# Turning 24 of 32 normalized row tiles by DMA transposes instead of TensorE transposes and ScalarE copies

## The chip, the cores and the metric

The kernel runs on one Trainium2 chip, on all 8 of its cores. The batch has four sequences of 4096 rows; two cores share a sequence, and each makes the output of 2048 of its rows. Nothing is exchanged between cores: both cores of a pair compute keys and values of all 4096 rows. The metric is the device time in microseconds of the slowest core.

## The reference, cut to what matters

One block of attention and feed-forward, in parallel, on the normalized input. In sizes: 4 x 4096 rows, width 1024, 16 heads (each with two score maps of depth 32 and a value of depth 64), hidden width 4096.

```python
xn = _layernorm(x, axis=-1)                       # mean and variance of each row
q = (xn @ Wq.T) * 32 ** -0.5; k = xn @ Wk.T; v = xn @ Wv.T
aw = softmax(q k^T)                               # 32 maps
aw = aw[:, :, 0] - lam * aw[:, :, 1]              # 16 differences of two maps
attn = (aw @ v) * rsqrt(mean(.^2) + 1e-5) * g * (1 - LAMBDA_INIT)
h = silu(xn @ w1.T * s1) * (xn @ w2.T * s2)
h = gelu(h @ h1.T * s); h = gelu(h @ h2.T * s)
out = x + attn @ Wo.T + (h @ w3.T) * s3
```

## The kernel before

The program of each engine is written out by hand, in order, with semaphores between the engines. It has three stages.

The first stage, to which the change belongs, takes the 4096 rows as 32 row tiles of 128 x 1024. A tile j goes this way: SyncE loads it (`load_x`, L856) into one of four buffers `xt`; VectorE takes its statistics (`stats_dve`, L1352 to L1355); ScalarE makes one over the deviation by a logarithm and an exponential (`rstd_act`, L1225 and L1227); VectorE writes the normalized tile in bf16 into one of three buffers `xnb` (`norm_dve`, L1364); TensorE turns it in eight 128 x 128 transposes into one of two PSUM tiles `ptr` (`turn_pe`, L1002); ScalarE copies these out of PSUM (`turn_act`, L1236) to their place in a block. A block is four turned tiles: blocks 0 to 3 are the core's own rows and stay in `xn_own`; blocks 4 to 7 go through the two buffers `xoth`, so that block 6 writes over block 4, and block 7 over block 5.

From the turned blocks TensorE makes the projections (L1162). A group is eight matmuls into one of four PSUM tiles `ppj`. There are 160 groups in five phases. Phase 0 has 96: first 32 value groups, two for each of the sixteen own tiles, then 64 key and query groups. Phases 1 to 4 take blocks 4 to 7, each with 8 key groups (which need all four tiles of the block) and then 8 value groups. VectorE casts a value group to the staging buffer (L1393), ScalarE scales a key or query group there (L1256), VectorE squares it (L1402), TensorE sums the squares (L1018). When a block's values, keys or queries are complete, SyncE stores them to DRAM (L946, L961). A group i may start when group i-4 has been taken out of `ppj`.

The tiles are woven into these groups. Four are turned ahead. After a group for which `turn_after` holds, each engine does its part for the next tile, counted by `turned`: TensorE turns tile `turned`, ScalarE copies it and makes the deviation of tile `turned + 2`, VectorE normalizes tile `turned + 1` and takes the statistics of `turned + 2`, SyncE loads `turned + 3`. In the value part of phase 0 this is so after every second group (tiles 4 to 15), then after groups 40, 53, 66 and 79 (tiles 16 to 19), and in phases 1 to 3 after groups 1, 5, 9 and 13 of the phase (tiles 20 to 31). The order on an engine is the order written: what stands behind a wait on VectorE or SyncE waits too. `load_x` waits for the normalization four tiles back, as it reuses its buffer.

GpSimd's queue fetches weights, with a cast from f32 to bf16: 2 x 1 MB each for values, keys and queries early on, one of the next stage's at once, the others as buffers come free.

The second stage makes the first hidden layer (L1198), beginning with a weight that is already there. The third weaves attention and the feed-forward by an order that a planner in the program fixes ahead of the run (L1042, L1052, L1110, L1127 and others). The change touches neither.

Of the kernel before, what the change touches and what calls it, by code (L numbers as in the profile page):

```python
# [41 lines left out]
NE, NWB, AVB = 6, 5, 4  # L42
H1, H2, W3 = "h1", "h2", "w3"
FULL, ROWS, COLS = 0, 1, 2


class Plan:
# [387 lines left out]
def build():  # L435
# [26 lines left out]
    def sem(n):  # L462
        return stack.enter_context(nc.semaphore(n))
# [103 lines left out]
    s_norm = sem("s_norm")  # L567
    s_turn = sem("s_turn")
    s_tcopy = sem("s_tcopy")
    s_proj = sem("s_proj")  # L570
    s_vcopy = sem("s_vcopy")
    s_kqcopy = sem("s_kqcopy")
# [277 lines left out]
    def load_x(sp, j):  # L850
# [4 lines left out]
            sp.wait_ge(s_norm, j - 3)  # L855
        sp.dma_start(xt[slot], x_d[128 * j:128 * (j + 1), :]).then_inc(s_xt[slot], 16)  # L856

    def wait_scratch(e):
        for slot in range(3):
            e.wait_ge(s_stg[slot], stored[slot])  # L860
# [70 lines left out]
    def sync_program(sp):  # L931
        for j in range(3):
            load_x(sp, j)
        turned = 0
        while turned < 4:
            load_x(sp, turned + 3)
            turned += 1
        for ph in range(NPH):
            for n, (b, kind, a, dh) in enumerate(phases[ph]):
                i = proj_at[ph] + n + 1  # L940
                if i == end_of[(b, kind)]:
                    st = stage_of[(b, kind)]
                    slot, _ = ring(st, 3)
                    if kind == "v":
                        sp.wait_ge(s_vcopy, n_vcopy[i])
                        sp.dma_start(v_s[:, :, 256 * b:256 * (b + 1)].rearrange("h p c -> p h c"),  # L946
                                     stg[slot].rearrange("p (h c) -> p h c", h=16)).then_inc(
                                         s_stg[slot], 16)
                    else:
                        sp.wait_ge(s_kqcopy, n_kqcopy[i])  # L950
                        for e in range(2):
                            src = stg[slot][64 * e:64 * (e + 1), :].rearrange(
                                "p (g t) -> p g t", g=8)
                            if kind == "k":
                                dst = k_s.rearrange("(g e) p t -> e p g t", e=2)[e][
                                    64 * (b % 2):64 * (b % 2 + 1), :,
                                    512 * (b // 2):512 * (b // 2 + 1)]
                            else:
                                dst = q_s.rearrange("(g e) p t -> e p g t", e=2)[e][
                                    :, :, 512 * b:512 * (b + 1)]  # L960
                            sp.dma_start(dst, src).then_inc(s_stg[slot], 16)  # L961
                if turn_after(ph, n) and turned < 32:
                    load_x(sp, turned + 3)
                    turned += 1
        wait_scratch(sp)
        load_q(sp, 0)
        load_k(sp, 0)
        load_v(sp, 0)
        load_k(sp, 1)
        load_v(sp, 1)  # L970
        load_q(sp, 1)
        for ot in range(32):
            slot, _ = ring(ot, 3)
            sp.wait_ge(s_gate, 2 * ot + 2)
            sp.dma_start(a_s[:, :, 512 * ot:512 * (ot + 1)].rearrange("c p t -> p c t"),
                         astg[slot].rearrange("p (c t) -> p c t", c=3)).then_inc(s_as[slot], 16)
        sp.wait_ge(s_up, 128)
        sp.wait_ge(s_silu, 64)
        wait_a_stores(sp)
        sp.dma_start(w3sb, w3s_d).then_inc(s_cdma[3], 16)  # L980
        for _, step, args in sync_order():
            step(sp, *args)
        for fs in range(2):
            sp.wait_ge(s_ft[fs], 16 * len([k for k in range(len(rows)) if k % 2 == fs]))
# [5 lines left out]


    def turn_pe(pe, j):
        if j >= 32:
            return
        pt = ptr[j % 2]
        pe.wait_ge(s_norm, j + 1)
        if j == 0:
            pe.wait_ge(s_const, 2)
        if j >= 2:
            pe.wait_ge(s_tcopy, j - 1)  # L1000
        for c in range(8):
            t = pe.transpose(pt[:, 128 * c:128 * (c + 1)], xnb[j % 3][:, 128 * c:128 * (c + 1)],  # L1002
                             identb)
        t.then_inc(s_turn, 1)
# [127 lines left out]
    def tensor_program(pe):  # L1132
# [3 lines left out]
        for ph in range(NPH):  # L1136
            for n, (b, kind, a, dh) in enumerate(phases[ph]):
                blk = block(b).rearrange("p (c t) -> p c t", c=8)
                i = proj_at[ph] + n
                pp = ppj[i % 4]  # L1140
                if i >= 4:
                    pe.wait_ge(s_vcopy, n_vcopy[i - 3])
                    pe.wait_ge(s_kqcopy, n_kqcopy[i - 3])
                pe.wait_ge(s_tcopy, 4 * b + (a + 1 if kind == "v" else 4))
                if b == 0 and kind == "v" and a == 0:
                    pe.wait_ge(s_w[dh], 16)
                elif b == 0 and kind == "k" and a % 4 == 0:
                    pe.wait_ge(s_w[2 + a // 4], 16)
                elif b == 0 and kind == "q" and a % 4 == 0:
                    pe.wait_ge(s_wq[a // 4], 16)  # L1150
                for ic in range(8):
                    if kind == "v":
                        lhs = blk[:, ic, 128 * a:128 * (a + 1)]
                        rhs = wbuf[dh][:, 512 * ic:512 * (ic + 1)]
                    else:
                        o = 512 * ic + 128 * (a % 4)
                        if kind == "k":
                            lhs = wbuf[2 + a // 4][:, o:o + 128]
                        else:
                            lhs = bufX[:, 4096 * (a // 4) + o:4096 * (a // 4) + o + 128]  # L1160
                        rhs = blk[:, ic, :]
                    t = pe.matmul(pp, lhs, rhs, start=(ic == 0), stop=(ic == 7))  # L1162
                t.then_inc(s_proj, 1)
                if stat_at[i]:
                    stat_pe(pe, stat_at[i])
                if turn_after(ph, n):
                    turn_pe(pe, turned)
                    turned += 1
        for ot in range(32):
            slot, landed = ring(4 + ot // 2, 5)  # L1170
            if ot % 2 == 0:
                pe.wait_ge(s_w[slot], landed)
            for at in range(2):
                hf = 1 - at
                if ot == 0 and at == 1:
                    pe.wait_ge(s_diag, 1)
                    pe.wait_ge(s_max, len(max_no))
                    pe.wait_ge(s_const, 14)
                    pe.matmul(pstat[0][:, 0:128], ones_f, diag_f, start=True, stop=True).then_inc(
                        s_biasp, 1)  # L1180
                for which in range(2):
                    pp = pM[2 * hf + which]
                    if ot:
                        if which == 0:
                            pe.wait_ge(s_silu, 2 * ot + at - 1)
                        else:
                            pe.wait_ge(s_gate, 2 * ot + at - 1)
                    elif at == 0:
                        pe.wait_ge(s_tcopy, 32)
                        pe.wait_ge(s_vcopy, n_vcopy[NPROJ])  # L1190
                        pe.wait_ge(s_kqcopy, n_kqcopy[NPROJ])
                    elif which == 0:
                        pe.wait_ge(s_bias, 1)
                    for ic in range(8):
                        o = 2048 * (ot % 2) + 1024 * which + 128 * ic
                        for cc in range(2):
                            x0 = 4096 * (2 * hf + cc) + 512 * ic
                            t = pe.matmul(pp[:, 512 * cc:512 * (cc + 1)], wbuf[slot][:, o:o + 128],  # L1198
                                          xn_own[:, x0:x0 + 512], start=(ic == 0), stop=(ic == 7))
                    t.then_inc(s_up, 1)  # L1200
# [26 lines left out]
        act.activation(st[:, 15:16], st[:, 14:15], AF.Exp, scale=-0.5).then_inc(s_rstd, 1)  # L1227

    def turn_act(act, j):
        if j >= 32:  # L1230
            return
        b, tt = divmod(j, 4)
        act.wait_ge(s_turn, j + 1)
        if b >= 6:
            act.wait_ge(s_proj, max(end_of[(b - 2, "k")], end_of[(b - 2, "v")]))
        act.activation(  # L1236
            block(b).rearrange("p (c t) -> p c t", c=8)[:, :, 128 * tt:128 * (tt + 1)],
            ptr[j % 2].rearrange("p (c t) -> p c t", c=8), AF.Copy).then_inc(s_tcopy, 1)
# [118 lines left out]
    def norm_dve(dve, j):  # L1357
# [1 line left out]
            return  # L1359
        st = lnst[j % 4]  # L1360
        dve.wait_ge(s_rstd, j + 1)
        if j >= 3:
            dve.wait_ge(s_turn, j - 2)
        dve.tensor_scalar(xnb[j % 3], xt[j % 4], st[:, 12:13], st[:, 15:16], OP.subtract,  # L1364
                          OP.mult).then_inc(s_norm, 1)

# [244 lines left out]
```

## Time and profile before

| | us |
|---|---|
| time, median of 3 runs | 3879.59 (3878.79 to 3879.87) |
| profiled execution, first to last instruction of the slowest core | 3878.9 |
| the eight cores in it | 3859.0 to 3878.9 |
| first stage, up to the first matmul of the second | 361.9 |
| second stage, up to the first of the third | 444.8 |

The profile's own time is its span; the runs' times are taken around the program, and the median stands 0.7 above the span. "PE" is TensorE's matmul row, "PEld" its weight loads, DVE VectorE, ACT ScalarE, SP SyncE; a name with q is the engine's sequencer. In the rows below, a time at the front is a start in us from the span's first instruction, the number after it how long the work took, and in square brackets stands how long the engine sat idle before it and what ended that. L and a number is a line of the kernel.

### The profile page before, as it was taken

The page shows a single profiled execution, that of the slowest core. Times are in us where ns is not written, and L with a number is a line of the kernel's source. Part 1 is how long each engine was busy: PE and PEld are TensorE (multiplying, and loading weights), DVE is VectorE, ACT ScalarE, POOL GpSimd, SP SyncE. Part 2 cuts the span into 40 slices and gives each one's busy share as a digit, 9 for nine tenths or more (in the row PEclk, how much of TensorE's full clock was granted, in tenths as well). Part 3 has the DMA queues.
Part 4 walks back from the last instruction along what each step waited for, and adds up shares of the span by engine and source line. Part 5 has one row for each costly group of instructions (what it writes and reads, how often), then busy time and mean ns, then how long its engine had stood idle before and what let it go on. Part 6 is the DMA issues. An engine that isn't in the chain of part 4 may idle for free.

```text
span 3878.9 us, 62175 instructions; the slowest of 8 cores (3859.0 to 3878.9 us)
## 1 busy us (share of the span) xinstructions
PE 3776.8 (97%) x21634; PEld 1512.0 (39%) x21634; DVE 2797.7 (72%) x1912; ACT 2705.8 (70%) x2687; POOL 176.7 (5%) x347
## 2 busy tenths in 40 slices
PE   5999999999999999999999998999999989999999
PEld 2444444433333333333333333333333333333333
DVE  4443111158888888888888897888888978888882
ACT  1332111158888888788888886888888868888881
POOL 0000000000000000000000000000000000000000
PEclk8999999999999999999999999999999989999999
DMA  8345455366666656886666568776765568666655
GB/s 183 101 107 110 104 103 107 70 124 127 130 129 126 126 132 180 167 163 130 126 128 129 127 182 173 132 130 131 132 127 132 173 146 158 126 129 129 127 124 166
DMA packets 162300, 518.49 MB, mean 134 GB/s; under 512 B 15408, under 2 KB 64560, under 8 KB 121040
## 3 DMA queue, kind: packets, MB, share of 16 engines
q0 software_dynamic: 46272, 341.99, 48.2%
q1 hardware_dynamic: 115728, 172.53, 15.2%
q8 instruction: 185, 3.03, 0.3%
q14 instruction: 115, 0.94, 0.1%
HBM read 772.41 MB, written 58.72 MB: 214 GB/s over the span
## 4 chain that ended last, share of the span: by engine, by line
PE 91%; DMA 4%; DVE 2%; issue 1%; ACT 1%; SPq 0%; DVEq 0%; ACTq 0%; POOLq 0%
PE psF L1042 47%; PE psV L1127 11%; PE pM L1198 11%; PE psM L1110 8%; PE ppj L1162 6%; PE psF L1052 4%; DMA xt<-x 2%; DVE acc L1476 1%; DMA wb<-h1m 1%; PE psF L1069 1%; PE psF L1081 1%; DMA vb<-v_scr 1%; ACT e L1304 1%; DVE accb L1480 0%; DMA wb<-w_b 0%
## 5 line engine op out<-in xcount | busy, mean ns | idle before, releaser
L1476 DVE TENSOR_TENSOR acc<-acc,e 128x2048 f32<-128x2048 f32 x832 | 1904.5, 2289 | 127.3 <-ACT e L1309 72.4
L1304 ACT ACTIVATE e<-psM,biasb 128x1536 bf16<-128x1536 f32 x1024 | 1576.1, 1539 | 428.0 <-PE psL L1110 221.2
L1042 PE MATMUL psF<-xn_own,wb 128*128 128x512 bf16 x4096 | 974.5, 381 | 12.1 <-DMA wb<-h1m 12.1
L1042 PE MATMUL psF<-bufX,wb 128*128 128x512 bf16 x4096 | 969.9, 381 | 8.5 <-DMA wb<-h1m 8.5
L1042 PEld LDWEIGHTS psF<-xn_own,wb 128*128 128x128 bf16 x4096 | 362.4, 98 | 501.8 <-issue 133.6
L1042 PEld LDWEIGHTS psF<-bufX,wb 128*128 128x128 bf16 x4096 | 363.6, 98 | 497.4 <-issue 125.4
L1127 PE MATMUL psV<-e,vb 128*64 128x512 bf16 x4096 | 492.5, 383 | 3.9 <-DMA vb<-v_scr 3.9
L1198 PE MATMUL pM<-xn_own,wb 128*128 128x512 bf16 x2048 | 442.3, 379 | 1.6 <-DVE stg L1393 1.1
L1110 PE MATMUL psM<-qb,kb 32*128 32x512 bf16 x3072 | 401.4, 385 | 11.9 <-ACT e L1304 8.6
L1309 ACT ACTIVATE e<-psR,biasb 128x512 bf16<-128x512 f32 x512 | 347.9, 679 | 0.1
L1309 ACT ACTIVATE e<-psL,biasb 128x512 bf16<-128x512 f32 x512 | 347.7, 679 | 0.1
L1273 ACT ACTIVATE t0b<-pM,scl 128x1024 f32<-128x1024 f32 x64 | 71.2, 1113 | 359.7 <-PE pM L1198 359.7
L1127 PEld LDWEIGHTS psV<-e,vb 128*64 128x64 bf16 x4096 | 211.5, 110 | 262.2 <-issue 105.8
L1198 PEld LDWEIGHTS pM<-xn_own,wb 128*128 128x128 bf16 x2048 | 200.2, 98 | 243.4 <-issue 2.2
L1512 DVE TENSOR_SCALAR gst<-psF,scl 128x512 f32<-128x512 f32 x256 | 191.3, 747 | 129.7 <-PE psF L1042 127.9
L1110 PEld LDWEIGHTS psM<-qb,kb 32*128 32x128 bf16 x3072 | 99.9, 90 | 442.7 <-issue 442.7
L1110 PE MATMUL psR<-qb,kb 32*128 32x512 bf16 x512 | 197.6, 386 | 0.0
L1110 PE MATMUL psL<-qb,kb 32*128 32x512 bf16 x512 | 197.4, 386 | 0.0
L1474 DVE TENSOR_TENSOR acc<-e 128x2048 f32<-128x2048 bf16 x64 | 146.5, 2289 | 39.8 <-ACT e L1309 39.2
L1441 DVE SCALAR_TENSOR_TENSOR astg<-pM,scl,t0b 128x1024 bf16<-128x1024 f32 x32 | 41.1, 1284 | 174.6 <-PE pM L1198 172.4
L1480 DVE TENSOR_TENSOR accb<-acc,e 128x2048 bf16<-128x2048 f32 x64 | 146.5, 2289 | 13.2 <-ACT e L1309 7.0
L1444 DVE SCALAR_TENSOR_TENSOR bufX<-pM,scl,t0b 128x512 bf16<-128x512 f32 x32 | 24.0, 751 | 174.8 <-PE pM L1198 174.8
(107 smaller groups left out, 2109.1 us busy)
## 6 DMA issues: line engine op xcount, KB each, us to landing
wb<-h1m POOLq DMA_DIRECT2D x128, 1024.0 KB, 9.5
wb<-h2m POOLq DMA_DIRECT2D x128, 1024.0 KB, 8.8
kb<-k_scr SPq DMA_DIRECT2D x128, 256.0 KB, 5.0
vb<-v_scr SPq DMA_DIRECT2D x128, 256.0 KB, 5.5
wb<-w_b POOLq DMA_DIRECT2D x32, 1024.0 KB, 6.5
xt<-x SPq DMA_DIRECT2D x32, 512.0 KB, 8.6
wb<-w12m POOLq DMA_DIRECT2D x16, 1024.0 KB, 11.6
a_scr<-astg SPq DMA_DIRECT2D x32, 384.0 KB, 9.3
```

The lines of the kernel that those rows point to most:

```text
L1042: t = pe.matmul(pf, wbuf[slot][:, 128 * n:128 * (n + 1)], src_of(kind, c)[:, 512 * n:512 * (n + 1)], start=(n == 0), stop=(n == 31))
L1052: t = pe.matmul(pf, src_of(kind, c)[:, 512 * n + 128 * tt:512 * n + 128 * (tt + 1)], wbuf[slot][:, 512 * (n % 8):512 * (n % 8 + 1)], start ...
L1110: t = pe.matmul(ps, kb[32 * k:32 * (k + 1), o:o + 128], qb[32 * k:32 * (k + 1), :], start=True, stop=True, tile_position=(32 * k, 0))
L1127: t = pe.matmul(psV[64 * m:64 * (m + 1), :], vb[:, o:o + 64], ee[:, e0:e0 + 512], start=(j == 0 and par == 0), stop=(j == PU - 1 and par = ...
L1162: t = pe.matmul(pp, lhs, rhs, start=(ic == 0), stop=(ic == 7))
L1198: t = pe.matmul(pp[:, 512 * cc:512 * (cc + 1)], wbuf[slot][:, o:o + 128], xn_own[:, x0:x0 + 512], start=(ic == 0), stop=(ic == 7))
L1304: act.activation(eb[i % NE][:, 0:1536], psM, AF.Exp, bias=biasb[:, h:h + 1]).then_inc(s_exp, 1)
L1309: act.activation(eb[i % NE][:, 1536:2048], psR if i % 2 == 0 else psL, AF.Exp, bias=biasb[:, h:h + 1]).then_inc(s_exp, 1)
L1474: dve.tensor_add(acc, eb[(i - 1) % NE], ee).then_inc(s_add, 1)
L1476: dve.tensor_add(acc, acc, ee).then_inc(s_add, 1)
L1480: dve.tensor_add(accb, acc, ee).then_inc(s_add, 1)
L1512: dve.tensor_scalar(gst[m % 3][:, o:o + 512], pf, ssc[:, a:a + 1], None, OP.mult).then_inc(s_evict, 1)
```

## The change

Tiles 0 to 7 are turned as before. From tile 8 on, SyncE issues a transposing DMA from the normalized tile in SBUF straight to its place in the block, with three semaphores in turn (`s_tdma`). It is issued one tile earlier than TensorE's turn was: at the place where TensorE turned tile j, SyncE now issues tile j + 1, right behind the load of tile j + 3. (Tiles 24 and 28, which write over a block that an earlier phase still reads, are held back to their own place, and the wait for that phase moves from ScalarE to SyncE.) Before the issue SyncE waits for the normalization. VectorE's normalization, which reuses `xnb` of three tiles back, waits for that tile's DMA instead of for TensorE. A projection group waits for the DMAs of its tiles: value groups for one, the first key group of a block for all four.

```diff
+PE_TURNS = 8
+    s_tdma = sems("s_tdma", 3)
+    def turned_by_dma(j):
+        return j % 3, 16 * len(range(PE_TURNS + (j - PE_TURNS) % 3, j + 1, 3))
+    def turn_ahead(j):
+        def held(k):
+            return k % 4 == 0 and k >= 24
+        first = j if j == PE_TURNS - 1 or held(j) else j + 1
+        return range(first, j + 1 if held(j + 1) else j + 2)
+    def wait_turned(e, j):
+        if j < PE_TURNS:
+            e.wait_ge(s_tcopy, j + 1)
+        else:
+            slot, landed = turned_by_dma(j)
+            e.wait_ge(s_tdma[slot], landed)
+    def turn_sp(sp, j):
+        if not PE_TURNS <= j < 32:
+            return
+        b, tt = divmod(j, 4)
+        sp.wait_ge(s_norm, j + 1)
+        if b >= 6:
+            sp.wait_ge(s_proj, max(end_of[(b - 2, "k")], end_of[(b - 2, "v")]))
+        sp.dma_start_transpose(
+            out=block(b).rearrange("p (c t) -> p c t", c=8)[:, :, 128 * tt:128 * (tt + 1)],
+            in_=xnb[j % 3]).then_inc(s_tdma[j % 3], 16)
@@ sync_program
                     load_x(sp, turned + 3)
+                    for j in turn_ahead(turned):
+                        turn_sp(sp, j)
@@ turn_pe, and turn_act likewise
-        if j >= 32:
+        if j >= PE_TURNS:
             return
@@ tensor_program
-                pe.wait_ge(s_tcopy, 4 * b + (a + 1 if kind == "v" else 4))
+                for j in [4 * b + a] if kind == "v" else range(4 * b, 4 * b + 4) if a == 0 else []:
+                    wait_turned(pe, j)
@@ turn_act
-        if b >= 6:
-            act.wait_ge(s_proj, max(end_of[(b - 2, "k")], end_of[(b - 2, "v")]))
@@ norm_dve
-        if j >= 3:
+        if 3 <= j < PE_TURNS + 3:
             dve.wait_ge(s_turn, j - 2)
+        elif j >= 3:
+            slot, landed = turned_by_dma(j - 3)
+            dve.wait_ge(s_tdma[slot], landed)
```

## Rows read from the trace of the kernel before

**Rows 1.** The page: busy time of each engine, and the chain that ended last.
```profile
PE 3776.8 (97%) x21634; PEld 1512.0 (39%) x21634; DVE 2797.7 (72%) x1912; ACT 2705.8 (70%) x2687; POOL 176.7 (5%) x347
PE 91%; DMA 4%; DVE 2%; issue 1%; ACT 1%; SPq 0%; DVEq 0%; ACTq 0%; POOLq 0%
```

**Rows 2.** Stretches: length, busy (instructions) by engine, PE clock, DMA share, GB/s.
```profile
47.00:79.00 32.00, 11.86 (x72) 5.95 (x72) 9.76 (x19) 3.87 (x9) 1.25 (x3) 0.78 1.00 188
79.00:105.00 26.00, 22.16 (x123) 11.02 (x124) 19.07 (x35) 8.11 (x17) 0.00 (x0) 0.88 0.49 137
119.10:355.00 235.90, 233.30 (x1223) 105.22 (x1222) 97.51 (x194) 76.79 (x140) 0.00 (x0) 1.00 0.40 101
```

**Rows 3.** The chain in order of time: start, us, what; around tile 10.
```profile
81.63 5.39 PE ppj L1162 x16
87.02 0.45 PE ptr L1002 x8
...
101.55 3.45 PE ppj L1162 x16
...
105.45 24.17 PE ppj L1162 x112
```

**Rows 4.** Who TensorE waited for, 0 to 355 us: total, times, longest.
```profile
PE ptr L1002 <- DVE xnb L1364: 49.5, 8, 20.4
PE ppj L1162 <- ACT xoth L1236: 1.8, 2, 0.9
PE pstat L1018 <- DVE sqb L1402: 0.8, 1, 0.8
```

**Rows 5.** Timeline of VectorE around its two waits for loads.
```profile
76.86 0.69 DVE L1352 BATCH_NORM_STATS2 lnst<-xt 128x6 f32<-128x512 f32 x1 [21.93 <-DMA xt<-x]
...
78.38 1.26 DVE L1393 CAST stg<-ppj 128x512 bf16<-128x512 f32 x2
79.56 0.80 DVE L1364 TENSOR_SCALAR xnb<-xt,lnst 128x1024 bf16<-128x1024 f32 x1
...
97.19 0.69 DVE L1352 BATCH_NORM_STATS2 lnst<-xt 128x6 f32<-128x512 f32 x1 [4.76 <-DMA xt<-x]
...
98.71 1.26 DVE L1393 CAST stg<-ppj 128x512 bf16<-128x512 f32 x2
```

**Rows 6.** Timeline of SyncE's issues.
```profile
51.35 17.03 SPq L856 DMA_DIRECT2D xt<-x  x1
...
88.35 1.17 SPq L856 DMA_DIRECT2D xt<-x  x1
...
256.40 1.24 SPq L961 DMA_DIRECT2D k_scr<-stg  x2
257.74 4.40 SPq L856 DMA_DIRECT2D xt<-x  x2
270.59 0.38 SPq L946 DMA_DIRECT2D v_scr<-stg  x1
271.06 3.21 SPq L856 DMA_DIRECT2D xt<-x  x2
...
301.90 0.38 SPq L946 DMA_DIRECT2D v_scr<-stg  x1
```

**Rows 7.** The page's DMA issues: count, KB each, us from issue to landing.
```profile
kb<-k_scr SPq DMA_DIRECT2D x128, 256.0 KB, 5.0
...
xt<-x SPq DMA_DIRECT2D x32, 512.0 KB, 8.6
...
out<-ft SPq DMA_DIRECT2D x32, 256.0 KB, 2.9
```

**Rows 8.** DMA of 240 to 262 us: packets, MB, share of 16 engines.
```profile
q1 hardware_dynamic: 2245, 3.00, 55.8%
```

**Rows 9.** The chain in order of time, phase 2: a load, and the statistics after it.
```profile
289.11 8.44 DMA xt<-x
...
298.65 0.60 DVE lnst L1352
```

More of the change, by code:

```diff
@@ L1188, in tensor_program @@
                     elif at == 0:
-                        pe.wait_ge(s_tcopy, 32)
+                        pe.wait_ge(s_tcopy, PE_TURNS)
                         pe.wait_ge(s_vcopy, n_vcopy[NPROJ])
@@ L1229, in turn_act @@
     def turn_act(act, j):
-        if j >= 32:
+        if j >= PE_TURNS:
             return
```

## Prediction

> **What bounds the kernel now.** I began with the page's first and fourth parts [rows 1]: TensorE is busy 97% of the span, and the chain that ended last runs through it for 91%. So work taken off TensorE's row, where it is the last to be ready, comes off the time. Next I cut the first stage into stretches [rows 2], since an average says nothing of it. From 119 to 355 us TensorE is busy 233.3 of 235.9 us and the DMA engines 0.40: there it alone is the bound. Before that it isn't: from 47 to 79 us it is busy 11.9 of 32 us, the DMA share is 1.00, and VectorE waits 21.9 us for the load of tile 10 [rows 5]. TensorE's own waits [rows 4] say the same: 49.5 us for normalized tiles, nearly all before 101 us, but only 1.8 and 0.8 us for ScalarE's copies and VectorE's squares. So there are two regimes: up to the end of phase 0's value groups (119.3 us: eight groups of 1.73 after 105.45 [rows 3]) what ends last is mostly a load's landing, and from there on it is TensorE's queue. The later stages are untouched and wait for the first; whatever it gains shifts them.
>
> **What the change takes off TensorE.** In the chain, the eight transposes of a tile take 0.45 us [rows 3] where the clock is at full. Tiles 16 to 31 lie in the regime bound by TensorE: 16 x 0.45 = 7.2 us. The two waits for a turned tile's copy go with the copies, 1.8 us, since a DMA issued six groups ahead (below) has landed. The 0.8 us wait for a square stood behind a ScalarE that was held up by one of these copies; I take it as gone. Sum from tile 16 on: 9.8 us. The 24 copies that ScalarE loses lie on no chain otherwise and bring nothing more.
>
> **The value groups of phase 0, step by step.** Groups there are numbered 0 to 31, two take 3.45 us [rows 3]. Nothing changes before the wait for tile 10: VectorE is stuck in that tile's statistics until 76.86 [rows 5], with group 10 not yet cast, so TensorE cannot start group 14 with or without its transposes. Now it starts at 81.63, after tile 10's normalization and turn. Without these it waits only for group 10's cast, the first of the pair that starts at 78.38: 79.1 us, 2.5 earlier. The slow start stays: PE's clock was 0.78 of full in the mean of that stretch [rows 2], between its levels of 1.2 and 2.4 GHz, and after the gap 16 matmuls took 5.39 instead of 3.45 us. Eight groups (14 to 21) then end at 79.1 + 1.9 + 8 x 1.73 = 94.9.
>
> The next wait is that for tile 14's load. SyncE issued it at 88.35 and it landed for 97.19 [rows 5, 6], 8.8 us later; behind it stood group 18's cast and so group 22, at 101.55. What comes ahead of the issue now: the transpose of tile 10 (its normalization ends at 79.56 + 0.80, 80.4 [rows 5]), the load of 13 (some 1.0 us of issue), the transpose of 11 (normalized a round of 3.45 later, 83.9), and the store of block 1, whose last cast comes at 85.2 instead of 87. With a price T of SyncE's time for a transpose of 2 us (below) this makes 82.4, 83.4, 85.9, 86.3: tile 14's load goes out 2.0 us earlier. I add 1.0 us to its landing for the transposes' bytes ahead of it: 96.1. Group 18's cast ends about 2.2 us after, at 98.3, and group 22 starts then; ten groups bring the end to 98.3 + 17.3 = 115.6, against 119.3 now: 3.7 us. The last transpose, tile 15's, is issued at about 102.5 and is wanted at 112. Tiles 8 and 9 are issued when SyncE comes free of the 17.03 us in which tile 10's load was stuck [rows 6], at 68.4, and wanted at 84.5. Load 13, which now stands behind the wait for tile 10's normalization, goes out at 82.4 and lands 8.6 us after [rows 7], at 91. Group 16's cast comes behind it at 93; TensorE has groups up to 19 without it, to 91.4, and then ends 20 and 21 at 96.6, still before 98.3: no cost.
>
> **The price of a transpose.** No row shows one. It moves 256 KB from SBUF to SBUF. Rows of this size on the same queue land after 2.9 us (stores to the output) to 5.0 (loads of keys) [rows 7]. Below, SyncE's time is that of its shortest issue, 0.4 us. Above: from 240 to 262 us the queue's 2245 packets of 1.3 KB took 16 x 22 x 0.558 / 2245 = 87 ns each on an engine [rows 8]. By bytes 256 KB are then 1.1 us; cut into the 1,024 row pieces of 128 columns that eight 128 x 128 turns consist of, 64 an engine, they are 5.6 us. I take 2 us on SyncE and 4 to land, nearer to the rows of equal size; the x loads of twice the size take 2.2 us a piece of SyncE when other descriptors are in the way [rows 6]. The ends stay for the range.
>
> A page speaks to this from both sides. "DMA: Bandwidth & Descriptors" of the Trainium skill (Latency and other measured facts) gives transposes 261 GB/s; by that a tile moves in 1.0 us and the sum stays as it is. "VectorE: DVE Perf Modes" (The three transpose paths) gives 1309 ns for one 128 x 128 by DMA against 390 ns by TensorE and advises TensorE where PSUM will do; eight in a row would be 10.5 us, which is the first rival's case. No run here shows either yet.
>
> **The new waits.** On SyncE: it waits for a normalization at each turn, with the next load and store behind it. In phases 1 to 3 a phase lasts 301.90 - 270.59 = 31.3 us [rows 6], 28.6 without the transposes and the wait. SyncE's issues in it are four loads, 4.40 + 3.21, two key stores, 1.24, and one value store, 0.38: 9.2 us; four transposes at 2 make 17.2, which fits. The tightest load there lands at 297.55 for statistics at 298.65 [rows 9]: 1.1 us of slack; it is issued ahead of its turn's transpose and only 0.45 us of PE's time before it goes. On VectorE: a normalization waits for the transpose of three tiles back, issued two turns ago, 7 us at the least. On TensorE: a value group comes eight groups (13.8 us) after its tile's issue, a block's first key group six (10.4 us) after the last tile's. All are covered at 4 us; the first to fail is the value part of phase 0, from T = 3 to 4 on.
>
> **Sum.** 9.8 + 3.7 = 13.5 us off the profiled span of 3878.9, 3865.4; the median stands 0.7 above the span: 3866. With all waits of the value part gone it would be 94.9 + 17.3 = 112.2, 3.4 us better; with T = 4 the part gains about nothing. Likeliest case: 3861 to 3871.
>
> **Rivals.**
> 1. *SyncE's queue becomes the bound, slower.* If a transpose holds the queue some 10 us, tiles 10 to 15 go out one behind the other from 80.4: 6 x (10 + 1.1) + 0.4 = 67, then 2 to land and two groups, 153 us against 115.6, +37. In phases 1 to 3 SyncE needs 4 x 10 + 9.2 = 49.2 us against 28.6, three times +20.6. With the -13.5: +86, 3965. It decides from (28.6 - 9.2) / 4 = 4.8 us a transpose; at 6 us it is 13 + 3 x 4.6 - 13.5: +13, 3893. For it: the small pieces, and a load on this very queue that held SyncE 17.03 us [rows 6]. Against: that one stood behind weight fetches at a DMA share of 1.00, and from 119 us on the share is 0.40 [rows 2].
> 2. *Loads come late, no change.* At T of 4 to 4.8 load 14 leaves at 92 and lands at 102, group 22 starts near 104.5 and the part ends at 122, 2.7 later than now; loads in later phases lose their 1.1 us of slack now and then. Of the 9.8 us about 5 are left: 3875. For it: tile 14 is already late by 4.76 us [rows 5]. Against: it needs twice my T.
> 3. *The gain is given back later.* The second stage starts on a weight long there and the third is TensorE's; no mechanism in the rows. 3879.
> 4. *More than forecast:* the value part loses its waits altogether and T is near its lower end: 3862 or less.
>
> **Chances.** The forecast 57%, rival 1 20%, rival 2 12%, rival 3 4%, rival 4 7%. About 0.2%, 8 us, is what a measurement of this kernel can tell from no change. Faster by more: the forecast, rival 4 and a little of 2, 65%. Within: most of 2 and 3, 15%. Slower: rival 1, 20%. The range reaches from 3859, below the forecast's own end by what rival 4 brings, to 3895, rival 1 at just over 6 us; what is left out is its worse part and the tail of rival 4.
>
> **What would show it.** Right: the chain from 119 us on holds no ptr and the groups between two squares sums follow each other 0.45 us closer; second stage starts at about 348 instead of 361.9; transposes on SyncE's row near 2 us; VectorE's second wait for xt shorter than 4.76. Wrong: TensorE or VectorE waiting on a DMA from xnb in phases 1 to 3 (rival 1), SyncE's issues above 4.8 us; waits for xt after 100 us (rival 2); a second stage that starts 13 us earlier with the end unmoved (rival 3). The prediction fails as a whole if a transpose costs SyncE or the rings more than 4.8 us.

## The result, and the profile after

The changed kernel takes 3868.5 us (median of 8 runs, 3866.8 at the lowest); the ratio to the kernel before, run beside it, is 0.9962, with a 95% interval of 0.9950 to 0.9973: 0.38% faster. Forecast were 3866 us and, by 3866 / 3879.6, 0.9965. Executions in which one die ran at a lower granted clock are left out of the ratios, and cores that did so in a profiled execution are left out of the means of its rows. The three times of before that stand ahead of the prediction (3878.8 to 3879.9) are at the lower end of the six that count, 3878.8 to 3889.6; so the ratio is not 3868.5 / 3879.6 = 0.9971. The change took off 11.1 us by the two medians and 14.7 by the ratio, where 13.5 were forecast.

The page of the changed kernel, to be read against [rows 1] and [rows 7]:

```profile
PE 3722.1 (96%) x21055; PEld 1502.5 (39%) x21442; DVE 2798.3 (72%) x1912; ACT 2685.5 (69%) x2663; POOL 177.4 (5%) x347
DMA packets 187643, 524.76 MB, mean 136 GB/s; under 512 B 40752, under 2 KB 89904, under 8 KB 146384
q1 hardware_dynamic: 141072, 178.83, 16.1%
```

TensorE's weight loads are 192 fewer, 24 tiles of eight; its matmul row lacks some records here (21055 for 21442), so its busy time isn't compared. ScalarE is 20.3 us less busy. The page of before has 162300 packets and 518.49 MB, and its queue q1 a share of 15.2%; the spans are 3866.6 us here and 3878.9 before. So a transposing DMA is 25343 / 24 = 1056 packets and 0.26 MB: nearly all of them the 1,024 row pieces of 256 B that the prediction named. Its share of the engines: 16.1% of 3866.6 less 15.2% of 3878.9, over 24, is 1.4 us (1.2 to 1.5 by rounding). This is an estimate: it takes the queue's other transfers to cost the same in both.

What SyncE issued on core 3, the core whose rows stand ahead of the prediction (start, us, what), and under it the tile view of the transposes of that core with the time from issue to landing:

```profile
50.46 17.14 SPq L858 DMA_DIRECT2D xt<-x  x1
67.69 2.99 SPq L887 DMA_TRANSPOSE xn_own<-xnb  x1
...
77.52 1.22 SPq L887 DMA_TRANSPOSE xn_own<-xnb  x1
...
83.88 0.38 SPq L979 DMA_DIRECT2D v_scr<-stg  x1
84.35 3.04 SPq L858 DMA_DIRECT2D xt<-x  x1
...
L887 SPq DMA_TRANSPOSE xoth<-xnb x16: 1217/2167/3067, 105.2 to 306.7; - x16
L887 SPq DMA_TRANSPOSE xn_own<-xnb x8: 1222/1434/2993, 67.7 to 98.8; - x8
...
DMA to landing us min/median/max: 3.1/4.8/8.2
```

A transpose holds SyncE 1.2 us at the least and 2.2 in the median of the sixteen later ones, and lands after 4.8; I had put 2 and 4. The timelines of VectorE and TensorE on the same core answer [rows 5] and [rows 3]:

```profile
73.95 0.69 DVE L1386 BATCH_NORM_STATS2 lnst<-xt 128x6 f32<-128x512 f32 x1 [19.21 <-DMA xt<-x]
91.82 0.69 DVE L1386 BATCH_NORM_STATS2 lnst<-xt 128x6 f32<-128x512 f32 x1 [3.84 <-DMA xt<-x]
...
76.52 16.84 PE L1198 MATMUL ppj<-wb,xn_own 128*128 128x512 bf16 x64 [16.39 <-DVE stg L1430]
94.43 17.44 PE L1198 MATMUL ppj<-wb,xn_own 128*128 128x512 bf16 x80 [1.07 <-DVE stg L1430]
```

A group is eight matmuls, so TensorE now runs 8 groups in one piece from the wait for tile 10, with no turn between them, and 10 after the wait for tile 14; what it waits for is a cast behind a load, not a normalization.

Three marks cut the span of every core: VectorE's wait for tile 10 ends, the first key group starts (value groups over), the second stage starts. The first is read from VectorE's timeline (73.95 above), the others are the first starts in the tile views of `ppj` and `pM`; for core 3 after these are 111.7 and 344.8:

```profile
L1198 PE MATMUL ppj<-xn_own,wb x256: 379/379/390, 111.7 to 214.3; 128*128 128x512 bf16 x128
L1234 PE MATMUL pM<-xn_own,wb x2048: 376/379/379, 344.8 to 787.6; 128*128 128x512 bf16 x187
```

| mean of 8 cores, us (range) | before | after | gain |
|---|---|---|---|
| tile 10 has landed | 74.6 | 73.3 | 1.3 |
| from there to the end of the value groups | 40.8 (39.2 to 42.2) | 39.0 (37.1 to 41.4) | 1.8 |
| from there to the second stage | 242.9 (242.8 to 242.9) | 233.1 (233.1 to 233.2) | 9.7 |
| from there to the end | 3511.3 | 3511.8 | -0.5 |
| second stage starts | 358.3 | 345.4 | 12.8 |

The gains are taken before rounding. Later at most 0.5 us is given back. The part after the value groups gained what was forecast to a tenth of a us on every core; the value groups gained less in the mean than on core 3. The 1.3 us by which tile 10 landed earlier are luck and not the change: nothing of the change comes before it, and in the other profiled executions in which nothing moves that load its mean over the cores lies anywhere from 72.5 to 76.0.

### The profile page after: what moved, and what is told of

The parts are those of the page before. It is cut to its first block, busy times and chain, and to the rows that moved or that the text cites. A ratio compares the mean times of both kernels' runs of the same rounds, so it can differ in the third digit from the quotient of the medians.

```text
span 3866.6 us, 61308 instructions; the slowest of 8 cores (3843.6 to 3866.6 us)
## 1 busy us (share of the span) xinstructions
PE 3722.1 (96%) x21055; PEld 1502.5 (39%) x21442; DVE 2798.3 (72%) x1912; ACT 2685.5 (69%) x2663; POOL 177.4 (5%) x347
## 3 DMA queue, kind: packets, MB, share of 16 engines
q1 hardware_dynamic: 141072, 178.83, 16.1%
## 4 chain that ended last, share of the span: by engine, by line
PE 88%; DMA 5%; DVE 3%; issue 3%; ACT 1%; DVEq 0%; ACTq 0%; SPq 0%; POOLq 0%
PE psF L1077 44%; PE pM L1234 11%; PE psV L1162 11%; PE psM L1145 8%; PE ppj L1198 6%; PE psF L1087 4%; DMA xt<-x 2%; DVE acc L1513 2%; DMA wb<-h1m 1%; PE psF L1104 1%; PE psF L1116 1%; DMA vb<-v_scr 1%; ACT e L1338 1%; DVE accb L1517 0%; DMA wb<-w_b 0%
## 5 line engine op out<-in xcount | busy, mean ns | idle before, releaser
L1077 PE MATMUL psF<-xn_own,wb 128*128 128x512 bf16 x3953 | 949.6, 381 | 26.7 <-issue 13.2
L1077 PE MATMUL psF<-bufX,wb 128*128 128x512 bf16 x3965 | 945.3, 380 | 26.6 <-issue 15.6
L1307 ACT ACTIVATE t0b<-pM,scl 128x1024 f32<-128x1024 f32 x64 | 71.3, 1114 | 359.6 <-PE pM L1234 359.6
```

The lines of the kernel that those rows point to most:

```text
L1077: t = pe.matmul(pf, wbuf[slot][:, 128 * n:128 * (n + 1)], src_of(kind, c)[:, 512 * n:512 * (n + 1)], start=(n == 0), stop=(n == 31))
```

## Experiments

For each run "value groups" (of phase 0) is the mean time from the first wait's end to their end, and "rest of the stage" the mean from there to the second stage.

**1. One half of the change at a time.** TensorE turns up to tile 15:

```diff
-PE_TURNS = 8
+PE_TURNS = 16
```

> DMA turns only for tiles 16 to 31; tiles 8 to 15 by TensorE and ScalarE as before. Theory A (the gain is TensorE's time: 16 x 0.45 us for the last sixteen tiles plus 2.6 us of waits behind ScalarE's copies, and apart from it a few us in phase 0's value groups): the value groups end where they ended before, the second stage starts 9.8 us earlier than before (mean of the cores 358.3, so 348.5), the time is 3870. Rival B (what the change gives comes from the value groups, where loads are late, and the later tiles were covered anyway): the second stage starts at 354 or later and the time is 3876 or more.

Ratio to before 0.9973 (0.9961 to 0.9986). On cores 4 to 7 the rest of the stage is 233.1 to 233.4, as after. DMA turns for tiles 8 to 15 only, the others by TensorE with their old waits:

```diff
-PE_TURNS = 8
+DMA_TILES = range(8, 16)
...
-        if not PE_TURNS <= j < 32:
+        if j not in DMA_TILES:
```

> DMA turns only for tiles 8 to 15; tiles 16 to 31 by TensorE and ScalarE as before. Theory A: the value groups end 3 to 5 us earlier, nothing else changes, second stage at about 354.5 in the mean of the cores, time 3876. Rival B: most of the gain, second stage at 349 or earlier, time 3870.

Ratio 0.9992 (0.9982 to 1.0002); rest of the stage 243.1 in the mean, 243.1 to 243.2 by core. The later sixteen tiles carry the gain; the value groups' share can't be told from nothing in the time. That is theory A, but its absolute figures missed: the second stage starts at 355.0 in the first run (cores 4 to 7) and at 359.6 in the second, and 355.0 is what rival B had named. The value groups end later on this chip, and the times of before beside these runs, 3885 to 3896, are longer as well; what puts rival B out is the rest of the stage, 233.1 against 243.1, and the ratios. Within the value groups the two runs differ: 44.6 in the first (cores 4 to 7), 40.5 in the second. But the first does there what before does, and before took 40.8 in its profile, so 3.8 of these 4.1 us can come from the chip or the execution. What DMA turns are worth in the value groups is not settled by this pair.

**2. TensorE's half and ScalarE's half put back beside the DMA.** In the first run VectorE's normalization also waits, as before the change, for the turn of three tiles back.

```diff
+            pe.wait_ge(s_norm, j + 1)           # tiles 8 to 31
+            for c in range(8):
+                t = pe.transpose(ptr[j % 2][:, 128 * c:128 * (c + 1)], ...)
```

> The changed kernel with TensorE's eight transposes of each tile from 8 to 31 put back beside the DMA, into PSUM that nobody reads: they wait for the normalization as before, no copy follows. Theory A: this gives back TensorE's 0.45 us a tile and the wait for the normalization in the value groups: 7.2 + 3.7 us, second stage at about 356 in the mean of the cores (345.4 in the changed kernel), time 3879 less 2. Rival C (what counted was ScalarE's copies, which held up its scaling of the key groups): nothing is given back, second stage at 346.

```diff
+            act.activation(tscr..., ptr[j % 2]..., AF.Copy)     # tiles 8 to 31
```

> The changed kernel with ScalarE's copy of each tile from 8 to 31 put back beside the DMA, out of PSUM that stays as it was, into a place that nobody reads; no transposes. Theory A: a copy of 1.0 us delays at most one square and its sum: 0 to 0.8 us, second stage at 345.4 to 346.2 in the mean of the cores. Rival C: the copies' share comes back, 3 us or more, second stage at 348.5 or later.

The same two rows on core 3, first with TensorE's turns, then with ScalarE's copies:

```profile
L1206 PE MATMUL ppj<-xn_own,wb x256: 379/379/390, 119.3 to 223.4; 128*128 128x512 bf16 x128
L1242 PE MATMUL pM<-xn_own,wb x2048: 376/379/379, 359.3 to 802.1; 128*128 128x512 bf16 x187
```

```profile
L1199 PE MATMUL ppj<-xn_own,wb x256: 379/379/390, 109.6 to 213.1; 128*128 128x512 bf16 x128
L1235 PE MATMUL pM<-xn_own,wb x2048: 376/379/379, 344.3 to 787.1; 128*128 128x512 bf16 x187
```

240.0 and 234.7 us for the rest of the stage, against 233.1 (0.1 either way on all cores). TensorE's time is thus 6.8 of the 9.7 us, 0.43 a tile for sixteen; the copies' mere occupation of ScalarE is 1.6, more than the 0.8 I gave it. The last 1.3 are what is left over if the parts add up, and the wait for the turned tile's copy is what is left to explain them; no run puts that wait back alone. Ratios 0.9989 (0.9977 to 1.0002) and 0.9968 (0.9954 to 0.9981). Rival C has the smaller part. Its mark for the second run was met, 348.7 against "348.5 or later", but of the 3.3 us over the 345.4 of after 1.4 are tile 10's landing and 0.3 the value groups; 1.6 of the 9.7 us come back by the copies. The first run's value groups take 41.8, 2.8 more than after.

**3. The price doubled and tripled.** Each transpose again, into space that nobody reads, with the semaphore's count raised to match:

```diff
+        for n in range(1):                       # range(2) in the second run
+            sp.dma_start_transpose(out=tscr[n][j % 3]..., in_=xnb[j % 3]).then_inc(
+                s_tdma[j % 3], 16)
```

> The changed kernel with each transposing DMA issued a second time, into space that nobody reads, and waited for with the first: the price of a transpose is doubled. A transpose takes SyncE 1.2 us at least and 2.1 in the middle, so 4 us for two. The bound of 4.8 us a tile (theory A: SyncE's issues of four loads, the stores and four turns have to fit in a phase's 28.4 us) is not reached: from the end of the value groups to the second stage it stays at 233.1 us, or up to 1 us more; the value groups end 1 to 3 us later after tile 10's landing (39.0 us in the mean of the cores). Rival D (the issue itself is cheap and only a full ring makes it long, so that what bounds is the DMA engines' 1.4 us a tile): the same here. Time 3870.

> The changed kernel with each transposing DMA issued three times. Theory A: 3 x 2 = 6 us of SyncE a tile is over the bound of 4.8: 4 x 6 + 9.2 = 33 us against 28.4, three phases, so that the part from the value groups' end to the second stage takes 233 + 14 = 247 us, and the value groups end some 8 us later: time 3890. Rival D: at 1.24 us an issue, 3.7 us a tile, everything after the value groups stays hidden (233 to 235 us), the value groups end 2 to 5 us later, time 3873.

| mean of 8 cores, us | once | twice | three times |
|---|---|---|---|
| value groups | 39.0 | 44.8 | 55.4 |
| rest of the stage | 233.1 | 233.4 | 242.5 |
| second stage starts | 345.4 | 350.8 | 370.6 |
| ratio to before | 0.9962 | 0.9991 | 1.0056 |

(Intervals of the last two: 0.9963 to 1.0020, 1.0035 to 1.0077.) TensorE's waits from 100 us on, slowest core, with three:

```profile
PE ppj L1202 <- DVE stg L1434: 10.2, 4, 5.6
PE ppj L1202 <- DMA bufX<-xnb: 7.7, 3, 5.3
```

Doubled, the value groups pay 5.8 us and the rest is still hidden; tripled, the rest pays 9.4 and the sum is slower than before. So there is a knee between two and three times the price, as rival 1 has it: on core 3 SyncE spends 4.0 us a tile with two and 5.5 with three (means of the last eleven tiles), and 4.8 had been worked out. With three, phase 2's store of keys comes 33.0 us after phase 1's and phase 3's another 32.3 us later, against 28.5 and 28.5 after the change. D's hidden rest at three is wrong, and A's 14 us was too much. Which queue is the bound is not shown, though: the copies triple the DMA engines' work too, and their share on core 3 is 1.06 from 265 to 330 us, where it was 0.77 after the change from 245 to 302. Twice cost the value groups more than the 1 to 3 us of either theory: a round of loads there has no slack, as the prediction's "from T = 3 to 4 on" says of that part.

**4. Loads ahead of the store.** The load of tiles 10, 14 and 18 is issued before the store of the finished value block:

```diff
+                    if ph == 0 and kind == "v" and turn_after(ph, n):
+                        load_x(sp, turned + 3)
                     if kind == "v":
                         sp.wait_ge(s_vcopy, n_vcopy[i])
...
-                    load_x(sp, turned + 3)
+                    if not (ph == 0 and kind == "v" and i == end_of[(b, kind)]):
+                        load_x(sp, turned + 3)
```

> The changed kernel with the loads of tiles 10, 14 and 18 issued ahead of the store of a finished value block, not behind it. Theory E (what is left in the value groups is the landing of these loads, tile 14's behind a store of 1 MB in 512 B pieces): tile 14 lands some 4 us earlier against tile 10, the second wait of TensorE goes (1 to 4 us, and where the clock fell after it 1.7 us more), time 3863. Tile 10's load no longer stands behind the store, but the loads behind it do: of its 20 us wait two groups' time, 3.5 us, may go. Rival F (SyncE's transposes and their waits are what holds the loads up, not the store): no change, 3868.

Second stage at 342.4 in the mean, 3.0 us earlier than after; ratio 0.9955 (0.9938 to 0.9973). The time doesn't resolve it from after's 0.9962; the marks do, and on no core does the second stage start later than 343.7. VectorE's wait for tile 14 went (0.3 us at the most), but a wait of 2.3 to 4.5 us for tile 15 took its place, and one of 11.4 to 19.4 us for tile 11 that for tile 10. SyncE, core 3:

```profile
49.80 0.39 SPq L981 DMA_DIRECT2D v_scr<-stg  x1
50.53 20.42 SPq L887 DMA_TRANSPOSE xn_own<-xnb  x1
71.05 0.50 SPq L858 DMA_DIRECT2D xt<-x  x1
```

What comes next behind the store is stuck in its issue, 17.14 us for a load in the changed kernel, 20.42 for a transpose now, and tile 11's load, behind that, takes tile 10's place as the late one. E holds for the direction, not for the size.

**5. Fetches that are not wanted yet.** GpSimd's fetch of the query weights put off from tile 7's landing to tile 15's:

```diff
-        pool.wait_ge(s_xt[3], 32)
+        pool.wait_ge(s_xt[3], 64)
         for half in range(2):
             pool.dma_start(bufX[...], wq_d[half])
```

> The changed kernel with GpSimd's fetch of the query weights, and with it all that its queue holds behind (the next stage's first weight), put off from tile 7's landing to tile 15's. Theory E: the 20 us wait for tile 10 is the DMA engines at a share of 1.00 with fetches that are wanted only 80 us later or more; its load then lands in 8 to 10 us after its issue at 50, VectorE's wait shrinks from 20 to 4 us, and the whole first stage ends 13 to 16 us earlier: second stage at 331, time 3854. Rival G (the load is late because of the store of the first value block ahead of it in the same queue): the wait stays above 12 us, time above 3862.

A miss: ratio 1.0003 (0.9979 to 1.0027), second stage at 351.8, 6.3 later than after. VectorE, TensorE and SyncE on core 3:

```profile
106.57 0.69 DVE L1386 BATCH_NORM_STATS2 lnst<-xt 128x6 f32<-128x512 f32 x1 [18.24 <-DMA xt<-x]
...
61.56 14.00 PE L1198 MATMUL ppj<-wb,xn_own 128*128 128x512 bf16 x64 [1.84 <-DVE stg L1430]
...
109.18 8.35 PE L1198 MATMUL ppj<-wb,xn_own 128*128 128x512 bf16 x32 [16.20 <-DVE stg L1430]
...
50.76 0.39 SPq L979 DMA_DIRECT2D v_scr<-stg  x1
51.24 2.46 SPq L858 DMA_DIRECT2D xt<-x  x1
...
84.86 18.18 SPq L887 DMA_TRANSPOSE xn_own<-xnb  x1
```

The long wait did go (1.84 for 16.39), so G is wrong; but the fetch, now issued from 80.64 to 84.2, delayed tile 17's load (issued at 82.77), whose statistics stand in VectorE's order ahead of casts of value groups, by 18 us. I had taken tile 15's for the last load that matters, and the expectation of the next run names tile 16's, which is one too low. These rows also say what the stuck issue goes with. Behind the same store tile 10's load is now held 2.46 us and not 17.14; the long hold, 18.18, has moved with GpSimd's fetch to a transpose that no store stands right ahead of.

**6. Both edits, the fetch behind tile 17.**

```diff
-        pool.wait_ge(s_xt[3], 32)
+        pool.wait_ge(s_xt[1], 80)
```

> The changed kernel with two further edits: the loads of tiles 10, 14 and 18 ahead of a value block's store (as in the run with loads first), and the fetch of the query weights, with what is queued behind it, put off to tile 17's landing, the last load that a value group waits for through VectorE. Theory E (the waits of the value groups are DMA traffic that is not wanted yet; put off only to tile 15's landing it hit tile 16's load instead): the value groups end at 96 to 100 in the mean of the cores against 112.3, 233.1 us follow plus 0 to 4 us in which the first query group may wait for its late weights; second stage at 330 to 334, time 3852 to 3857. Rival H (the same bytes have to move before the key and query groups, so that the wait only moves on to the query groups): second stage at 342 or later, as with loads first alone, 3865.

> The kernel before with the same two edits, TensorE and ScalarE turning all tiles. It tells what the DMA turns are worth where loads no longer set the value groups' pace. Theory A: from the value groups' end to the second stage 242.9 us as before, 9.8 more than with DMA turns; in the value groups TensorE pays its 0.45 us for each of eight tiles and starts after the normalization instead of before it: 4 to 6 us. Together 14 to 16 us behind the run with both edits on the changed kernel. Rival I (in the value groups DMA turns bring only what they give by their different waiting on loads): 10 to 11 us behind.

> The run with both edits and DMA turns from tile 4 on instead of 8. Tiles 4 to 7 are turned while the value and key weights still come in, DMA share 0.9 to 1.0. Theory J (a transposing DMA lands late there and a value group has only 13.8 us of cover, and SyncE, which waits for normalizations, issues the loads behind later): the value groups end 2 to 10 us later than with turns from tile 8. Rival K (TensorE is idle there anyway, and four tiles' 0.45 us are hidden): within 1 us of it.

> The changed kernel itself once more, on the chip on which the others of this call run, so that they are compared with it and not with a run on another chip. From the value groups' end to the second stage 233.1 us on every core; the value groups end 37 to 42 us after tile 10's landing, the upper end where TensorE's clock falls to 1.2 GHz after the wait for tile 14; ratio to the kernel before 0.996.

| all on one chip | value groups end | second stage | ratio to before (interval) |
|---|---|---|---|
| after again | 112.5 | 345.6 | 0.9953 (0.9932 to 0.9975) |
| after, both edits | 94.9 | 328.1 | 0.9913 (0.9894 to 0.9933) |
| before, both edits | 94.8 | 339.3 | 0.9937 (0.9913 to 0.9960) |
| both edits, turns from tile 4 | 97.1 | 330.3 | 0.9926 (0.9899 to 0.9953) |

(The last row is the mean of six cores.) VectorE's waits for loads and TensorE's in the value groups, core 3, after with both edits:

```profile
60.34 0.69 DVE L1389 BATCH_NORM_STATS2 lnst<-xt 128x6 f32<-128x512 f32 x1 [1.91 <-DMA xt<-x]
...
49.71 27.79 PE L1201 MATMUL ppj<-wb,xn_own 128*128 128x512 bf16 x128
80.11 14.09 PE L1201 MATMUL ppj<-wb,xn_own 128*128 128x512 bf16 x64 [2.61 <-DVE stg L1433]
```

Of VectorE's first wait 1.9 us are left, TensorE runs through it, and nothing takes its place; the query groups do not wait (rest of the stage 233.3 in the mean), so H is out. This version, 3854 us in the median, beats both kernels, by 0.87% and by about 0.4%. The intervals of the two ratios, 0.9894 to 0.9933 and 0.9932 to 0.9975, only just touch, and the second stage starts 17.5 us earlier than in the repeat of the changed kernel. It also shows the DMA turns for what they are: without crowded loads they bring nothing in the value groups (94.9 against 94.8), and in the rest of the stage 244.5 - 233.3 = 11.2 us. That is rival I, against my 4 to 6 us more. The likely reason in the value groups, read from core 3's rows alone: the transpose behind the second store is held 5.86 us, so tile 15's load goes out at 73.27, where the kernel before with both edits sends it right behind that store at 68.03. In the rest of the stage, three of the eight cores of the kernel before with both edits take 242.8 to 242.9 us, as without the edits, which is 9.7 more than with DMA turns; on the others TensorE waits longer for ScalarE's copies, on core 5 4.6 us (the row below) where it was 1.8, and on cores 5 and 7 the granted clock was 0.99 and 0.98 from 200 to 345 us:

```profile
PE ppj L1165 <- ACT xoth L1239: 4.6, 2, 3.1
```

Turns from tile 4 on end the value groups 2.2 us later, as J said; which of J's two reasons it is was not traced.

## Why the prediction was right, and where it was not

- *What is taken off TensorE from tile 16 on, 9.8 us:* measured 9.7 (9.7 to 9.8 by core), and the mechanism is the one forecast. That it is right to a tenth is luck, as two errors cancel: 16 x 0.45 = 7.2 was 6.8 (TensorE's turns put back, second experiment), and the 2.6 of waits were 2.9, in them 1.6 by which a copy delays ScalarE's other work, which I had at 0.8.
- *The value groups, 3.7 us:* the term that was mis-sized. On core 3, whose rows it was read from, it was 42.2 - 37.8 = 4.4. In the mean of the cores it was 1.8. Core 3 had the longest stretch of all before. Three things make up the shortfall in the mean. VectorE's wait for tile 14 ended only 0.4 us earlier against that for tile 10 (18.5 us behind it, 18.9 before), where 97.2 - 96.1 = 1.1 had been forecast; the wait itself grew from 3.5 to 4.7 us. TensorE starts 2.6 us after that wait on core 3, not 2.2. And three cores lost 1.5 to 1.7 us, 0.6 in the mean, by something for which the sum had no term. On core 5 TensorE, without its turns, reaches the wait for tile 14 sooner and sits idle for longer:

```profile
95.76 19.11 PE L1198 MATMUL ppj<-wb,xn_own 128*128 128x512 bf16 x80 [4.28 <-DVE stg L1430]
...
94.00:98.00 4.00, 2.24 (x7) 0.93 (x8) 3.79 (x8) 0.50 (x2) 0.00 (x0) 0.79 0.89 276
98.00:102.00 4.00, 4.00 (x16) 1.61 (x15) 3.90 (x8) 0.79 (x3) 0.00 (x0) 0.79 0.63 173
```

  The same ten groups take 19.11 us there and 17.44 on core 3: after 4.28 us of idleness the granted clock was down to 0.79 of full in the mean of these two stretches (columns as in [rows 2]), which is part of them at 1.2 GHz, and 1.7 us went. It happened on the cores that had idled 4.28, 3.81 and 2.73 us, not on those that had idled 1.04 to 2.67. The length of the gap alone does not decide it: in the repeat of this kernel it happened after 3.59, 2.75 and 2.54 us and not after 3.20.
- *Tile 14's load 2.0 us earlier:* it was issued at 84.35 for 88.35, 4.0 earlier, of which 2.9 is that tile 10 had landed earlier in this execution; it landed 7.5 us on, so the 1.0 us that I added for the transposes' bytes was not paid on this core. Against tile 10 it was issued 1.1 us earlier, not 2.0.
- *The price of a transpose, 2 and 4 us:* 1.2 to 3.1 of SyncE, 2.2 in the middle, 4.8 to land. The upper bound by pieces, 5.6, was far off: a packet of 256 B costs an engine 1.4 us / 66 = 21 ns, not the 87 ns of a 1.3 KB one, so that price goes more by bytes than by count (both are estimates from shares).
- *"DMA: Bandwidth & Descriptors" of the Trainium skill (Latency and other measured facts):* by its 261 GB/s, a tile is 1.0 us by estimate; the trace makes it 262 KB in 1.4 us, 187 GB/s, slower and of no consequence here. *"VectorE: DVE Perf Modes" of the Trainium skill (The three transpose paths)*, 1309 ns for one 128 x 128: a DMA of eight of them landed in 3.1 us at the least and 4.8 in the median, so the estimate of 10.5 us did not come. Its 390 ns against 1309 did not decide for TensorE here either, since TensorE is the bound while the DMA engines stand at a share of 0.40.
- *The new waits:* covered, as said. From 110 us on TensorE waits 0.4 us for a square, which I had taken as gone, and 0.2 us for ScalarE on the slowest core; no engine there waits for a DMA. SyncE waited for normalizations 39.8 us in all on that core, 13 times.
- *Rival 1:* it did not come; at three times the price what it describes does, with SyncE's queue or the DMA engines as the bound. *Rival 2:* its place, the value groups, is where the doubled price was paid. *Rival 3:* 0.5 us, nothing. *Rival 4* did not come.

That the forecast of 3866 comes so near to 3868.5 is in part luck. The profiled span fell by 12.3 us, and the forecast was 13.5. In the mean of the cores 9.7 + 1.8 = 11.5 us are the change's, 1.3 are tile 10's landing, and 0.5 are lost later; so the value groups' shortfall of 1.9 us is partly made good by a load that came early by chance. Besides, the slowest core is what is timed, and which one that is changed between executions.

## What to carry to other kernels

Where one engine is the bound and its queue holds a side job that another path can do, the side job's own slots are most of the gain (6.8 of 9.7 us here), the waits around them the rest, and a stretch bound by transfers gives little beyond and nothing that is sure. Before a faster path is credited in a stretch with waits, read the stretch on all cores: taking work off the engine makes it wait longer, and on some cores that costs its clock. And look at what fills the DMA engines while something waits: putting off a fetch by some 40 us, with three loads moved ahead of stores, let the second stage start 6.3 us sooner than the change itself did on the same chip (339.3 against 345.6; the ratios, 0.9937 and 0.9953, do not part them), but only once the fetch was past the last load that anyone waited for.

## What the runs showed of the hardware

- A transposing DMA of 128 x 1024 bf16 from SBUF to SBUF is 1056 packets, mostly of 256 B, takes the 16 engines some 1.4 us (estimate from the shares of q1) and SyncE at least 1.22 us, where the shortest issue of a plain load took 0.33, and lands in 3.1 to 8.2 us.
- An issue on SyncE can be held for long while GpSimd's fetches keep the DMA engines busy: 17.14 us for a load behind a 1 MB store of 512 B pieces (DMA share 1.01 from 50 to 68 us), 20.42 for a transpose in the same place. With the fetch put off, the load behind the same store is held 2.46 us, and the long hold comes where the fetch now is: 18.18 us for a transpose. The store's own issue took 0.39 us; the hold stands on the row of an instruction after it. That a full queue of descriptors is the cause is likely but not shown.
- From the value groups' end to the second stage, 233 us of TensorE's work differed by 0.1 us between the eight cores, and again in the repeat; before that point cores differ by up to 8 us (107.7 to 116.0 at the value groups' end), and so do the landings of their loads. Small terms are read from the former kind of stretch.
